# Twelve output-projection weight pieces: from the V pass to Q's first column groups

**Profile.** One profiled execution on the slowest core, in us unless ns is written; L12 is line 12 of the kernel. 1 busy time (PEld: TensorE's weight loads), 2 busy tenths in 40 slices (PEclk: granted clock), 3 DMA queues, 4 the chain that ended last, 5 costly groups with the idle time before them and its releaser, 6 DMA issues.

```text
span 2975.8 us, 42154 instructions; the slowest of 8 cores (2954.5 to 2975.8 us)
## 1 busy us (share of the span) xinstructions
PE 2882.9 (97%) x14420; PEld 1375.3 (46%) x14538; DVE 1477.3 (50%) x2200; ACT 908.4 (31%) x1195; POOL 545.3 (18%) x458
## 2 busy tenths in 40 slices
PE   6999999999999998999999999999899999999999
PEld 2444444544445544554454444544344444444444
DVE  5665545334102322555455545554233457777775
ACT  3222211000024333444344434443222323333331
POOL 0100022222111112222222222222122201110000
PEclk9999999999999999999999999999999999999999
DMA  7887779777645457565866676656743374444442
GB/s 193 222 229 212 194 230 244 207 225 200 185 156 191 145 171 234 177 190 162 251 194 191 180 224 200 186 171 193 224 127 118 98 251 142 142 142 143 150 153 94
DMA packets 336305, 546.01 MB, mean 183 GB/s; under 512 B 83776, under 2 KB 225616, under 8 KB 335200
## 3 DMA queue, kind: packets, MB, share of 16 engines
q1 hardware_dynamic: 316256, 474.03, 51.6%
q0 software_dynamic: 19552, 69.28, 8.3%
q10 hardware_dynamic: 288, 0.01, 0.0%
HBM read 348.73 MB, written 196.62 MB: 183 GB/s over the span
## 4 chain that ended last, share of the span: by engine, by line
PE 83%; DMA 5%; DVE 5%; issue 3%; ACT 2%; SPq 1%; DVEq 0%; POOL 0%; ACTq 0%; POOLq 0%
PE pb L532 53%; PE pb L329 15%; PE pb L493 11%; PE pb L457 2%; DMA nx<-s_n 1%; PE pb L379 1%; PE pb L466 1%; DMA s_g<-hf 1%; ACT t L992 1%; DVE kst L686 1%; ACT hl L997 1%; SPq L1516 1%; DMA wb<-wd 1%; DVE acc L634 1%; DMA s_wd<-wb 0%
## 5 line engine op out<-in xcount | busy, mean ns | idle before, releaser
L532 PE MATMUL pb<-nx,ring 128*128 128x512 bf16 x5376 | 1181.5, 380 | 22.1 <-DMA ring<-s_wgu 12.3
L532 PEld LDWEIGHTS pb<-nx,ring 128*128 128x128 bf16 x5376 | 525.7, 98 | 641.5 <-issue 31.8
L329 PE MATMUL pb<-w,xt 128*128 128x512 bf16 x2960 | 657.0, 382 | 12.6 <-DMA xt<-hl 5.8
L532 PE MATMUL pb<-wdn,hr 128*128 128x512 bf16 x2634 | 579.4, 380 | 6.7 <-DMA wdn<-s_wd 3.3
L329 PEld LDWEIGHTS pb<-w,xt 128*128 128x128 bf16 x3024 | 294.6, 98 | 363.5 <-issue 17.2
L532 PEld LDWEIGHTS pb<-wdn,hr 128*128 128x128 bf16 x2688 | 262.9, 98 | 323.1 <-issue 7.0
L1155 ACT COPY ps<-pb 128x512 f32<-128x512 f32 x336 | 194.9, 584 | 594.3 <-PE pb L532 592.1
L493 PE MATMUL pb<-xt,w 128*128 128x512 bf16 x1536 | 338.4, 381 | 1.4 <-DMA xt<-s_xT 1.4
L1298 POOL TENSOR_TENSOR ps<-ps 128x512 f32<-128x512 f32 x112 | 152.7, 1364 | 996.5 <-ACT ps L1155 996.5
L493 PEld LDWEIGHTS pb<-xt,w 128*128 128x128 bf16 x1536 | 150.4, 98 | 176.7 <-issue 3.6
L1302 POOL TENSOR_TENSOR ps<-ps 128x512 f32<-128x512 f32 x112 | 154.8, 1382 | 397.7 <-ACT ps L1155 397.7
(11 more groups left out here) (99 smaller groups left out, 2013.1 us busy)
## 6 DMA issues: line engine op xcount, KB each, us to landing
ring<-s_wgu SPq DMA_DIRECT2D x96, 896.0 KB, 5.8
s_g<-hf SPq DMA_DIRECT2D x192, 256.0 KB, 7.1
hb<-s_g SPq DMA_DIRECT2D x64, 768.0 KB, 6.2
x<-x SPq DMA_DIRECT2D x64, 512.0 KB, 7.0
xt<-s_xT SPq DMA_DIRECT2D x64, 512.0 KB, 7.6
nx<-s_n SPq DMA_DIRECT2D x28, 1024.0 KB, 14.5
s_wgu<-wb SPq DMA_DIRECT2D x24, 896.0 KB, 5.0
s_xT<-xt POOLq DMA_DIRECT2D x32, 512.0 KB, 4.7
```

Source lines behind the costliest of these rows:

```text
L329: i = e.matmul(pb[bank], tile[:, a, k, :], wsl[slot][:, b, k, hs[h]], start=k == 0 and (a, b) == (0, 0), stop=last, skip_group_check=True)
L532: i = e.matmul(bank, lhsT, rhs, start=m in OPENS and n == 0, stop=n == len(pairs) - 1, skip_group_check=True)
```

**Starting point.**

| what | value |
|---|---|
| time of three runs | 2977.65, 3122.57, 3328.0 us |
| the profiled execution's own time | 2977.29 us |
| its span, slowest core | 2975.8 us (cores 2954.5 to 2975.8) |
| TensorE (PE) busy | 2882.9 us, 97% |
| VectorE (DVE) busy | 1477.3 us, 50% |
| ScalarE (ACT) busy | 908.4 us, 31% |
| GpSimd (POOL) busy | 545.3 us, 18% |
| HBM | 183 GB/s over the span |

**Computes.**

```python
# x: (16, 2048, 1024); 16 heads of 64; HIDDEN = 3072
x0 = layernorm(x)                      # no gain or bias
xn = layernorm(x0, ln_g, ln_b)
q, k, v = xn @ Wq.T + bq, xn @ Wk.T + bk, xn @ Wv.T + bv
q = softmax(q, over the 64 of a head); k = softmax(k, over the tokens)
attn = einsum('bnhd,bnhl->bhdl', k, v)
x = x + x0 + einsum('bnhd,bhdl->bnhl', q, attn)
h = layernorm(x)
gate, up = h @ (w_gate / 127).T, h @ (w_up / 127).T      # int32 weights
x = x + (silu(gate) * up) @ (w_down / 127).T
```

**Patch.** The V pass makes one piece per chunk in its first 24 chunks and none after that. The twelve pieces of the output projection are loaded, summed and stored beside Q's first groups: GpSimd issues the load of piece 24 + n + 1 in group n, VectorE sums all twelve ahead of its `y` steps, and SyncE stores piece 24 + n in group n, so that the last store stands before the first `y_fetch` (block 1, group 4). The first loads of normalized blocks (`load_nx`) also wait for the last three stores.

```diff
 NPIECE = 3 * NPAIR
+NVPIECE = 2 * NPAIR
...
 def pieces_at(c):
-    return range(max(c, 2 * c - 28), max(c + 1, 2 * c - 26))
+    return range(c, min(c + 1, NVPIECE))
...
     # vector, behind attend_done(1)
+        for n in range(NVPIECE, NPIECE):
+            piece_sum(n)
         for turn in range(1, (NBLK - 2) * NDT * 4 + 1):
...
     # gpsimd, V pass
             for n in pieces_at(c):
-                if n + 1 < NPIECE:
-                    piece_load(n + 1)
+                piece_load(n + 1)
...
     # gpsimd, Q groups
+                if NVPIECE + n + 1 < NPIECE:
+                    piece_load(NVPIECE + n + 1)
                 w.wait_ge(*e_qexp.at(n))
                 e.dma_start(out=s_qT[k, :, b * 512:(b + 1) * 512], in_=qs[:, n % 3, :]).then_inc(*d_qst[n % 3](n))
...
     # sync, end of the V pass
-        piece_store(NPIECE - 1)
+        piece_store(NVPIECE - 1)
...
     # sync, Q groups
         for b in range(NBLK):
             for k in range(NDT):
+                if NVPIECE + NDT * b + k < NPIECE:
+                    piece_store(NVPIECE + NDT * b + k)
                 if b == 1 and k == 4:
                     y_fetch(YORDER[0])
...
     # sync, load_nx, the first block's
             else:
+                for k in range(NPIECE - 3, NPIECE):
+                    w.wait_ge(*d_wbs[k % 3].at(k))
                 w.wait_ge(*e_attend.at(NCH - 1))
```

**Forecast.** The prediction took TensorE as the bound where the change acts, DMA second. From 2977 us, minus 7 at V's end plus about 13 in Q gave 2983 us, range 2965 to 3003.

**After the run.** The kernel now needs 0.68% more time.

Over 20 runs of each kernel the changed one takes 3026.05 us in the median and the one before 3023.74 us. The ratio of the two is 1.0068, with a 95% interval of 1.0039 to 1.0098, some 12 to 30 us. That ratio leaves out runs in which one die was held at a lower clock and runs more than 1.5% above the fastest of their own kernel, which takes out eight runs of the kernel before at 3022.72 to 3048.45 us and keeps the changed kernel's up to 3052.64 us. With one limit for both, 3100 us, the means are 3017.0 us (17 runs) and 3026.0 us (14 runs): 9.0 us or 0.3% more, give or take some 11 us by their scatter. The profiled execution of the changed kernel took 3018.29 us (span 3016.8 us on core 1); the kernel before, 2977.29 us.

A forecast was written before the change was run, and what follows sets the result against it.

The forecast's parts named there:

- The end of V gives 6 to 8 us back.: End of the V pass: with its last chunks free of pieces, 6 to 8 us return, clock included.
- A piece costs about 8 us beside Q, twelve some 85 to 95.: Q's first groups: Q's traffic leaves 0.57 of the DMA engines, so a piece needs about 8 us, twelve 85 to 95.
- TensorE stalls 8 to 18 us at group 16.: In Q: the fetch behind the twelfth store makes ScalarE hold group 12's exponential, so TensorE stalls 8 to 18 us.
- The sum: Whole kernel: from 2977 us, minus 7 at V's end, plus about 13 in Q, gives 2983 us.
- If the pieces keep up with the groups, the time is 2969 us.: Other side, in Q: three buffers keep up, the fetch lands before 85 us, only V's gain stays; no separate chance.
- the base: Whole kernel: the starting time of 2977 us, from which the forecast's gain and loss were counted.
- The rival that transfers beside Q slow TensorE by themselves: In Q: transfers cost TensorE time wherever the fetch stands; first-output stretch 95 us or more, ratio 1.002 or more; no chance.

**Why the prediction was wrong, and where it was right.**

**The main cause of the measured outcome.** Twelve pieces keep the DMA engines full for Q's first 80 us (busy shares 0.93 and 1.03 on core 1, clock 1.00). The fetch for the first attention output goes out only behind the twelfth store, 90.4 to 96.2 us into Q, though ScalarE needs its data ahead of the exponential of column group 12 (counted from 0) and TensorE needs that before group 16, 83 us into Q. TensorE stops there for 13.3 to 21.1 us on all eight cores. With the fetch alone made late and no piece moved it stopped for 11.2 to 15.2 us; with eight pieces in place of twelve not at all. On the four cores without a lowered clock Q is 17.8 us longer for it, and a gain of 5.1 us at the end of V pays back less than a third of that.

**Where the time went, in the sum.** On cores whose mean granted clock stayed above 0.9875 (undisturbed cores) the profiled spans average 2968.9 us before and 2978.1 us after: minus 5.1 up to Q's start, plus 17.8 inside Q, minus 3.5 behind it (not traced), together plus 9.2 us, or 0.3%.

**"The end of V gives 6 to 8 us back."** Right in kind, somewhat too high: the waits for the values' copy and for Q's first tokens shrank or went, DMA fell from 0.98 to 0.26 there and the granted clock stayed at 1.00 in place of 0.87, and Q began 5.1 us earlier.

**"A piece costs about 8 us beside Q, twelve some 85 to 95."** Right: the fetch behind the twelfth store went out 90.4 to 96.2 us into Q. The price had been taken as a share of all DMA engines, and that was the right currency. With six buffers in place of three the last sum was done by about 76 us into Q, yet the last store let the fetch out only at 93.7 us, at a DMA share of 1.04. The Trainium skill's page "DMA: Bandwidth & Descriptors", section "Issuing engines are not separate DMA queues", says that transfers started by different engines run on the same 16 DMA engines. The trace agrees: from 794 to 893 us on core 1 GpSimd's queue (loads, and the stores of q) took 43.9% of the 16 engines' time and SyncE's (piece stores, tokens) 48.7%.

**"TensorE stalls 8 to 18 us at group 16."** The place and the chain (store, fetch, ScalarE's group 12, TensorE) were as said; the size was 13.3 to 21.1 us, on four cores within the forecast and on four above it. The sum counted from the first attention output, 85.7 us into Q, but TensorE stops at group 16, 2.6 us sooner. Left out was the way back: the six matmuls after the wait took 2.72 us, 0.45 us each against about 0.22 at full clock; the granted clock of the stretch is 0.50, the lower level (1.2 GHz in place of 2.4), after 21 us of idling. The Trainium skill's "TensorE: Matmul & The Clock Gate", section "What's actually happening", has the rule for it, that idling lowers the clock and activity releases it; this trace agrees: the granted clock fell to 0.50 in the wait and was back at 1.00 some 5 us after it (904 us on core 1).

**"If the pieces keep up with the groups, the time is 2969 us."** With eight pieces it came true: the first attention output 84.2 us into Q, and a mean of 2966.1 us against 2973.0 before on undisturbed cores. With twelve it did not, even with six buffers in place of three: TensorE still waited 11.7 to 17.8 us.

**What put the time outside the range: the base.** The prediction counted from 2977 us, the profiled time and the lowest of the three times then known. That is an execution in which no core had such a stretch of lower clock as now follows; over 20 runs the kernel before has a median of 3023.74 us. In the profile after, four cores (0, 1, 4 and 5) ran from about 242 to 404 us, in the K pass, at a granted clock of 0.81, and end some 31 us behind the other four (3009.3 against 2978.1 us on average), with the same instructions that the kernel before has there. Cores of the kernel before lose clock as well: in its 23 runs beside the experiments 16 of 184 had a mean clock between 0.974 and 0.9875, and they took 3002.5 us against 2973.0 (28 more were lower still). The time is that of the slowest of eight cores, so one such core is enough. This is the step that failed: the base of 2977 us put the loss of clock at nothing and gave no reason, where a core that has it loses about 30 us and the median of the kernel before stands 46 us above 2977.65. So 3026.05 us came out, above the upper bound of 3003. The change of plus 6 us that the sum added stands beside 9.2 on undisturbed cores.

**What stays open.** The ratio of 1.0068, some 20 us, is more than the 9.2 us of the undisturbed cores. With one limit of 3100 us for both kernels the means are 9.0 us apart, and the scatter of the times puts that anywhere from about -2 to 20 us; the cost is read from the undisturbed cores of one profile of each kernel. Whether the change makes the lower clock likelier is not shown. Each of the 20 runs of the changed kernel had at least two cores with a mean clock below 0.9875. For the kernel before the cores of those 20 runs were not recorded; two took 2977.65 and 2984.01 us and all others 3004 us or more, while of its runs beside the experiments those with eight undisturbed cores took 2980.3 to 2986.6 us. So it was probably hit in most of the 20 as well; that is inferred from times alone. In the profile it begins ahead of the first instruction that the change alters.

**The rival that transfers beside Q slow TensorE by themselves** fell: at DMA shares of 0.81 to 1.03 the windows without a wait have TensorE busy for 40.00 of 40 us at clock 1.00. What remains of twelve pieces once the fetch stands ahead of the last stores is another wait for the same late pieces: Q was then still 361.4 to 365.9 us long against 352.6 to 355.4, as VectorE, which takes the sums in order, waited 12.46 us for the last load while TensorE waited for VectorE's next step.

**What to carry to other kernels.**

Work moved beside a stage that has idle engines is free only until the first thing that stands behind it in some engine's order is needed: divide its DMA time by the share of the DMA engines that is free there, and hold the end against that moment. Here eight pieces made it and cost nothing; with twelve the fetch went out 7 to 13 us after it, and TensorE waited 13 to 21 us. And where the time is that of the slowest of eight cores, count from the median of many runs and not from the best, hold the runs of both kernels to the same limit, and compare stages on cores of equal clock.

**What was unexpected of the hardware.**

A core can run for some 160 us at a granted clock of 0.81 with TensorE busy throughout: on core 1, 150.00 of 150 us from 250 to 400 us, with one chunk's 48 matmuls in 12.78 us, or 266 ns each, against 216 ns at full clock (384 in 83.05 us at Q's start). It is neither 0.50 nor 1.00, and the rows of single microseconds show 0.81 too. On core 1 the clock had gone to 0.50 in a wait of 6.8 us for VectorE, was 1.00 from 238 to 241 us, then 0.81 until 404 us, and 1.00 again with TensorE still busy. Core 7 had waited 7.3 us at the same place and had a clock of 1.00 from 250 to 350 us, so the wait alone does not decide it.

It comes to neighbouring cores together: 0 and 1, 4 and 5 in this profile, and in each of the 20 runs of the changed kernel the cores below 0.9875 were whole pairs (0 and 1, 2 and 3, 4 and 5, 6 and 7). Nor is it tied to this place in the kernel: with eight pieces beside Q, cores 4 and 5 were at 0.81 from 400 to 520 us, and with the fetch alone made late so were cores 2 and 3, in the V pass. It costs such a core about 30 us, three times what the change costs. What sets it off no run here tells.
